# Splitting the second token group inside attention, and shifting the logits first

### Which function is being tuned?

```python
def _L0_ffn_ref(x, gate_w, base_gate_up, base_down, expert_gate_up, expert_down):
    base_y = _silu_mul(x @ base_gate_up) @ base_down
    xf = x.reshape(-1, h)
    probs = softmax((xf @ gate_w).astype(float32), axis=-1)
    w, idx = top_k(probs, 2)
    w = w / w.sum(axis=-1, keepdims=True)
    comb = zeros((n, n_exp)).at[arange(n)[:, None], idx].add(w)
    out = zeros_like(xf)
    for e in range(n_exp):
        y = _silu_mul(xf @ expert_gate_up[e]) @ expert_down[e]
        out = out + comb[:, e:e + 1] * y
    return out.reshape(b, s, h) + base_y
x = layernorm(x + self_attention(x))
x = layernorm(x + cross_attention(x, ctx_512))
x = layernorm(x + ffn(x))
```

### Which lines change?

GpSimd splits group 1 inside attention too, at the residual of sequence 14. The result goes to the place of self-attention's transposed queries (`q_s`), a tile that now lives through both blocks; the split waits until the last scores of self-attention have read it. The operations of the split themselves are the same. At the start of the second block VectorE shifts the logits ahead of the memsets and the cast. The semaphores are counted anew.

```diff
+        queries = sb("queries", [P, 2, 8 * S], F32R)
+        group1 = queries[:].rearrange("p a (k n) -> p a k n", k=2)
...
-        q_s = two("q_s", [P, 8, S], F32R)
+        q_s = [queries[:, p].rearrange("p (n t) -> p n t", t=S) for p in range(2)]
...
                 if seq.off == GROUP0_SPLIT:
                     pool.wait_ge(split_stored[0], 16 * EXPERTS * 2)
-                    pool.wait_ge(sem["x2_read"], TILES)
-                    pool.tensor_copy(group0[:, 0], xT2[:, :, 0:GROUP]).then_inc(group0_high, 1)
-                    pool.wait_ge(group0_high, 1)
-                    pool.tensor_tensor(group0[:, 1], xT2[:, :, 0:GROUP], f32(group0[:, 0]), ALU.subtract).then_inc(group0_low, 1)
+                    split_group(0, group0)
+                if seq.off == GROUP0_SPLIT + 1:
+                    split_group(1, group1)
+
+            def split_group(g, parts):
+                rows = xT2[:, :, GROUP * g:GROUP * g + GROUP]
+                pool.wait_ge(sem["x2_read"], TILES * (g + 1))
+                if g:
+                    pool.wait_ge(sem["s_main_full"], 2 * B)
+                pool.tensor_copy(parts[:, 0], rows).then_inc(parts_high, 1)
+                pool.wait_ge(parts_high, g + 1)
+                pool.tensor_tensor(parts[:, 1], rows, f32(parts[:, 0]), ALU.subtract).then_inc(parts_low, 1)
...
-        xg_hi = [group0[:, 0], sb("xg_hi1", [P, 2, GROUP], F32R)[:]]
-        xg_lo = [group0[:, 1], sb("xg_lo1", [P, 2, GROUP], F32R)[:]]
+        xg_hi = [group0[:, 0], group1[:, 0]]
+        xg_lo = [group0[:, 1], group1[:, 1]]
...
-            pool.tensor_copy(xg_hi[1], xT2[:, :, GROUP:2 * GROUP]).then_inc(sem["xg_hi"], 1)
-            pool.wait_ge(sem["xg_hi"], 1)
-            pool.tensor_tensor(xg_lo[1], xT2[:, :, GROUP:2 * GROUP], f32(xg_hi[1]), ALU.subtract).then_inc(sem["xg_lo"], 1)
...
+            shift_logits()
             dve.memset(ones_b[:], 1.0)
             dve.memset(either[:, B:B + 1, :], 0.0)
             dve.wait_ge(route_loaded, 16)
             dve.tensor_copy(earlier_b[:], earlier).then_inc(sem["tables"], 1)
-            shift_logits()
             choose_first()
...
                 if c == 0 and h == 0:
-                    pe.wait_ge(sem["xg_hi"] if g else group0_high, max(g, 1))
+                    if g < 2:
+                        pe.wait_ge(parts_high, g + 1)
+                    else:
+                        pe.wait_ge(sem["xg_hi"], g - 1)
```

More of the change, by code:

```diff
@@ L212, in decoder_layer @@
         group0 = halves0[:].rearrange("p a n -> p (a n)")[:, 0:4 * GROUP].rearrange("p (a k n) -> p a k n", a=2, k=2)
+        queries = sb("queries", [P, 2, 8 * S], F32R)
+        group1 = queries[:].rearrange("p a (k n) -> p a k n", k=2)
         route_cst = sb("route_cst", [P, ROUTE_COLS])
         route_loaded = both.enter_context(nc.semaphore("route_loaded"))
-        group0_high = both.enter_context(nc.semaphore("group0_high"))
-        group0_low = both.enter_context(nc.semaphore("group0_low"))
+        parts_high = both.enter_context(nc.semaphore("parts_high"))
+        parts_low = both.enter_context(nc.semaphore("parts_low"))
         base_loaded = both.enter_context(nc.semaphore("base_loaded"))
@@ L222, in decoder_layer @@
                   gate_w, gate, base_hi, base_lo, base_dn, base_loaded, base_split, expert_w, split, split_stored, xT2, x2, x2_stored,
-                  logits, halves0, group0, group0_high, group0_low, routing, route_cst, route_loaded, scores, early_up)
+                  logits, halves0, group0, queries, group1, parts_high, parts_low, routing, route_cst, route_loaded, scores, early_up)
         experts(nc, split, split_stored, route_cst, route_loaded, x2, x2_stored, shared, stream, xT2, eps, ident, logits, base_hi, base_lo,
-                base_dn, base_loaded, base_split, halves0, group0, group0_high, group0_low, scores, early_up, out)
+                base_dn, base_loaded, base_split, halves0, group0, group1, parts_high, parts_low, scores, early_up, out)
 def attention(nc, x, xT, ctx, ctxT, wqkvT, bqkv, woT, bo, consts, stream, ident, eps, base_gu, base_down,
               gate_w, gate, base_hi, base_lo, base_dn, base_loaded, base_split, expert_w, split, split_stored, xT2, x2, x2_stored,
-              logits, halves0, group0, group0_high, group0_low, routing, route_cst, route_loaded, scores, early_up):
+              logits, halves0, group0, queries, group1, parts_high, parts_low, routing, route_cst, route_loaded, scores, early_up):
     score_ring, prob_ring, sum_ring, misc_ring = rings()
@@ L997, in early_half @@
                     pe.wait_ge(base_split, 2)
-                    pe.wait_ge(group0_low, 1)
+                    pe.wait_ge(parts_low, 1)
                     pe.wait_ge(sem["c_exp"], 4 * B)
@@ L1020, in experts @@
 def experts(nc, split, split_stored, cst, route_loaded, x2, x2_stored, shared, stream, xT2, eps, ident, logits, base_hi, base_lo,
-            base_dn, base_loaded, base_split, halves0, group0, group0_high, group0_low, scores, early_up, out):
+            base_dn, base_loaded, base_split, halves0, group0, group1, parts_high, parts_low, scores, early_up, out):
     with ExitStack() as scope:
@@ L1308, in group_low @@
             def group_low(g):
-                dve.wait_ge(sem["xg_hi"], g)
+                dve.wait_ge(sem["xg_hi"], g - 1)
                 dve.tensor_tensor(xg_lo[g % 2], xT2[:, :, GROUP * g:GROUP * g + GROUP], f32(xg_hi[g % 2]), ALU.subtract)\
@@ L1586, in base_half @@
                 if c == 0 and h == 0:
-                    pe.wait_ge(sem["xg_lo"] if g else group0_low, max(g, 1))
+                    if g < 2:
+                        pe.wait_ge(parts_low, g + 1)
+                    else:
+                        pe.wait_ge(sem["xg_lo"], g - 1)
                 for k in range(2):
```

### What does the profiler show before the change?

The page is one execution under the profiler, slowest core; times in us unless marked ns, Lnnn a source line. Parts: engine busy times, 40 slices in busy tenths (PEclk is TensorE's granted clock), DMA queues, the critical chain, the costliest instruction groups (busy, mean ns, idle before and its releaser), DMA issues. The chain is left out here.

```text
span 589.6 us, 10845 instructions
## 1 busy us (share of the span) xinstructions
PE 534.2 (91%) x3172; PEld 395.6 (67%) x3187; DVE 397.7 (67%) x825; ACT 318.3 (54%) x687; POOL 307.9 (52%) x355
## 2 busy tenths in 40 slices
PE   1877999999999999987788999999999999999983
PEld 1644666666566566544366788888888888888872
DVE  3469999999999999988548834444444444445394
ACT  3566999998888889876523112222222222223255
POOL 3688788899877787764120213444444433322080
PEclk9899999999999999999999999999999999999999
DMA  7555485555554445340029601176276461110714
GB/s 222 187 188 194 157 310 168 186 182 188 197 198 171 151 153 179 126 143 19 10 58 387 233 28 54 54 260 217 101 256 204 143 228 42 54 44 14 251 36 142
DMA packets 54438, 90.44 MB, mean 153 GB/s; under 512 B 6284, under 2 KB 25231, under 8 KB 54384
## 3 DMA queue, kind: packets, MB, share of 16 engines
q1 hardware_dynamic: 50640, 80.43, 39.8%
q0 software_dynamic: 3744, 9.31, 5.1%
HBM read 56.18 MB, written 34.47 MB: 154 GB/s over the span
## 5 line engine op out<-in xcount | busy, mean ns | idle before, releaser
L543 ACT ACTIVATE prob<-scores 128x1024 f32<-128x1024 f32 x96 | 98.4, 1027 | 19.5 <-PE scores L957 12.6
L1243 ACT ACTIVATE silu<-scores 128x512 f32<-128x512 f32 x54 | 32.2, 598 | 132.3 <-PE scores L1633 101.2
L1188 POOL DMA_INDIRECT chosen_y<-lane_hot,to_row x39 | 40.0, 1026 | 121.0 <-DVE lane_hot L1429 116.6
L1409 DVE TENSOR_TENSOR hT<-hiddenT,hT 128x512 fp32r<-128x512 f32 x39 | 27.0, 692 | 86.6 <-ACT hT L1249 86.6
L678 DVE TENSOR_REDUCE max_c<-scores 128x8 f32<-128x1024 f32 x64 | 77.7, 1215 | 7.3 <-PE scores L947 6.1
L1628 PE MATMUL scores<-weights,halves 128*128 x156 | 68.6, 440 | 0.3 <-issue 0.3
L487 POOL TENSOR_TENSOR halves<-raw_w,halves 128x512 fp32r<-128x512 f32 x48 | 61.2, 1307 | 1.3 <-ACT halves L618 1.3
L1629 PE MATMUL scores<-weights,halves 128*128 x156 | 61.7, 396 | 0.0
L1182 POOL DMA_INDIRECT rows<-x,from_row x39 | 38.2, 980 | 38.0 <-DVE from_row L1388 25.8
L957 PE MATMUL scores<-q_c,k_c 128*128 128x512 f32 x128 | 45.7, 439 | 9.6 <-DVE max_c L678 5.3
L947 PE MATMUL scores<-k_c,q_c 96*128 96x512 f32 x128 | 44.9, 432 | 5.5 <-DVE max_c L678 2.1
(11 more groups left out here) (251 smaller groups left out, 1355.7 us busy)
## 6 DMA issues: line engine op xcount, KB each, us to landing
split_w<-halves SPq DMA_DIRECT2D x32, 768.0 KB, 5.1
weights<-split_w SPq DMA_DIRECT2D x8, 3072.0 KB, 13.4
raw_w<-in_expert_w SPq DMA_DIRECT2D x16, 768.0 KB, 4.8
weights<-chosen_y SPq DMA_DIRECT2D x8, 512.0 KB, 8.2
xT_in<-in_xT SPq DMA_DIRECT2D x16, 128.0 KB, 3.2
x_in<-in_x SPq DMA_DIRECT2D x16, 128.0 KB, 3.1
x<-stream SPq DMA_DIRECT2D x16, 128.0 KB, 2.3
ctxT_in<-in_ctxT SPq DMA_DIRECT2D x16, 96.0 KB, 2.3
```

The source lines that it names most:

```text
L543: act.activation(prob[:, m, :], scores[:, n, :], ACT.Exp, scale=scale).then_inc(sem[exped], 1)
L1188: pool.indirect_dma_start(out=shared, out_offset=bass.IndirectOffsetOnAxis(ap=to_row[:, j:j + 1], axis=0), in_=y_rows[j % 3], in_offset=No ...
```

### What were the times without the change?

| | before |
|---|---|
| time, median of 3 runs | 595.06 us (593.68 to 595.5) |
| profiled execution: time, span | 591.32 us, 589.6 us |
| TensorE busy in the span | 534.2 us (91%) |
| VectorE busy | 397.7 us (67%) |
| ScalarE busy | 318.3 us (54%) |
| GpSimd busy | 307.9 us (52%) |
| chain that ended last | TensorE 41%, VectorE 3%, ScalarE 2% of the span |

### Did it help?

The kernel now needs 1.3% less time.

| | before | after |
|---|---|---|
| time, median | 594.53 us (593.68 to 595.5, 4 runs) | 587.07 us (585.49 to 588.72, 4 runs) |
| ratio, 95% interval | | 0.9874 [0.9842, 0.9907] |
| profiled execution: time, span | 591.32 us, 589.6 us | 588.72 us, 587.0 us |
| mean granted clock in it | 0.992 | 0.987 |

The change makes the kernel 7.46 us faster (1.3%); 2.8 us were forecast. The two profiled executions stand only 2.60 us apart. A single profile need not stand for the median: of the kernel before, one profiled execution took 591.32 us, with 6.8 us of the first block (attention) at half clock, and another, further down, 597.39 us, with 17.1 us there. A second sample of the kernel after, further down, has a ratio of 0.9885 [0.9832, 0.9937], about 6.0 us.

What follows compares the result with a forecast made beforehand. TensorE was taken to bound the stage behind attention; closing its 2.79 us stop was to gain about 2.8 us, with nothing counted for the split in attention. Forecast 592.2 us, range 590.7 to 594.0.

Steps and rivals of the forecast that it cites:

- VectorE's shift of the logits: Start of the second block: freed of GpSimd's split and the cast, it ends at about 306.7 instead of 309.70, 3.0 us.
- The split in attention: Behind the residual at about 290.8: takes about 3.5 us, mostly in VectorE's idle 5.58 us; counted as nothing.
- the way to slower: Attention's last tiles: the split holds VectorE's statistics, the norm chain slips 3.5 us, about 597.5 us; chance of slower 0.05.
- the price of TensorE's stop: Stage behind attention: the 2.79 us stop ahead of L1584 closes, and nearly all arrives, about 2.8 us.

### Why was the prediction right in its mechanism and wrong in its size?

**What the change does was read rightly.** The forecast said that VectorE's shift of the logits ends late because GpSimd's split of group 1 runs beside it, that the silu and with it TensorE wait for that, and that both would move up by about 3 us. It happened so: the subtraction of the shift took 2.35 us before and 0.29 after, and TensorE's wait of 2.79 us is gone. With the split moved alone, in the old order of VectorE, the kernel took 587.93 us and the subtraction 0.29 us. With only the order changed, the routing table's cast took 2.25 us in place of 0.22 and ended 0.09 us behind GpSimd's subtraction: in either order the operation of VectorE that stood there ended with GpSimd's. The Trainium skill has this in "SBUF — State Buffer", section "SBUF: two separate sides": VectorE and GpSimd share one pair of ports, which is a lock between a GpSimd operation and one of VectorE that runs in a two-port mode, or that has two SBUF inputs while GpSimd's reads SBUF; whichever starts first has it for the whole instruction, and "the other fully blocks". The subtraction of 2.35 us agrees: it has two SBUF inputs, began 0.23 us behind GpSimd's and ended 0.15 us behind it.

**The split in attention was free, as forecast.** It ran for 3.55 us, and its subtraction, 2.37 us of that, lay in a wait of VectorE for TensorE of 5.91 us. VectorE's norm statistic beside GpSimd's cast took 0.41 us, as before. The price named for the way to slower, 597.5 us, doesn't come out of its own terms (595.06 + 3.5 is 598.6), but that way was not taken.

**The step that failed is the price of TensorE's stop.** The forecast took it as 2.8 us, the length of the wait, and put down nothing for the clock behind it. At full clock the stretch from the second block's first product to the first product with expert weights fell from 37.95 to 34.91 us, 3.04 us. But in four of six profiled executions in which TensorE stood still for 2.7 to 2.8 us, its clock fell to 1.2 GHz for 3.4 us right behind the stop, and the stretch took 39.2 to 39.5 us, so that the stop cost 4.3 to 4.6 us. With an addition of 3.02 us put on VectorE ahead of the shift, and GpSimd at rest, both came back: the wait (2.67 us) and the half clock behind it, and the kernel took 592.97 us. In none of the five profiles without such a stop (closed in three, split in two in one, filled with products in one) did the clock fall in this stretch. That the stop makes it fall is thus likely from eleven profiles, and not certain. "TensorE: Matmul & The Clock Gate" in the Trainium skill states, under "What's actually happening", that "the default state is throttled, and activity releases the throttle"; the rows behind the stop agree in those four executions, at 0.63 us for a product of 0.40, while in the other two the clock held.

**How that slipped in.** In two of the four profiled executions of the kernel before the clock held behind the stop, and the profile that the forecast was made from was one of them. It took 591.32 us where the median was 595.06, and the difference was not asked about. The forecast took the gain from an execution without the penalty and set it off against a median of executions of which some have it.

**The main cause of the measured gain** is the closed stop: 3.0 us of waiting, and 1.5 us of half clock behind it in the executions where the clock fell (39.48 - 37.96). Two executions with the same half-clock stretches in attention show both together. One, with the split at the start of the second block as before but its result in the new tile, took 593.27 us, and one of the kernel after 588.72. Their times stand 4.55 us apart, and the stretch from the second block's first product to the first product with expert weights 4.56 us. Medians say much the same: two kernels with the split inside attention, one of them with the stop put back by the addition on VectorE, measured 592.97 and 587.93 us on one chip, 5.0 us apart.

**What stays open.** The medians differ by 7.46 us, in the second sample by 6.0, so some 1.5 to 3 us are not accounted for by the stop. In the profiles such differences lie in attention, ahead of the second block's first product. In four profiled executions of the kernel before, that product started at 305.8, 306.2, 309.8 and 310.4 us, with 6.8, 6.8, 20.5 and 17.1 us of attention at half clock. In two of the kernel after it started at 306.3 and 308.6, with 10.2 us each; in the later one the products of the first 28.6 us ran slowly as well (0.99 us for a pair of score products that takes 0.58 later), in the other those of the first 18.7. Nor is it all in the whole execution's mean clock: the twelve of 38 further executions of the kernel before with a mean clock of 0.990 or more have a median of 591.39 us, the five such of eight of the kernel after one of 586.97, 4.4 us less, where the stop at full clock gives 3.0.

That these differences come from the change isn't shown. Against it speaks the kernel with the addition on VectorE, whose attention is that of the kernel after, and whose executions ranged from 588.8 to 596.28 us. The new place of the tiles alone gave 592.73 us with a ratio of 0.9966 [0.9925, 1.0007]. And filling the stop did not narrow the spread (589.31 to 597.29 us). The kernel with VectorE's order alone changed keeps the attention of before, and its stretch behind attention was 37.38 us long, 0.6 to 2.1 us shorter than before; yet it measured 589.64 us, a ratio of 0.992 [0.9872, 0.9968] or some 4.8 us. So medians of these kernels can part by more than that stretch accounts for, by a cause that no run isolates. The likeliest reading is that attention's half-clock stretches vary from execution to execution and the eight timed executions of the kernel after had few; that is argued, not shown.

### What carries over to other kernels?

Look at an operation of VectorE that takes many times what its form takes elsewhere, and see which operation of GpSimd ends with it; here, moving GpSimd's work to where VectorE waits anyway gave back the whole difference, 2.35 us to 0.29. Price a stop of a busy TensorE at more than its length where the products behind it may run at half clock: here 2.7 to 2.8 us of waiting cost 3.0 us, or 4.3 to 4.6 where the clock fell. Before a gain is set off against a median, ask why the profiled execution differs from the median, and look at the granted clock in several executions.

### What did the runs show that was not expected?

A stop of 2.67 to 2.79 us was followed by a fall of the clock in four of six executions, and not in the other two of the same length; a stop of 0.27 and another of 1.66 us did not lower it in the one profile that has them. Each fall behind the stop lasted 3.4 us and cost 1.2 to 1.5 us. Reordering VectorE alone moved the hold from a 0.29 us subtraction to a 0.22 us cast, and the hold was nearly as long there (2.25 us).
